# ScalarE makes the experts' whole silu, the attention drains in another order, and the last batch is prepared one part a step

### What is the reference?

```python
x = x + attention(layernorm(x))                  # 16 heads of 64, causal
h = layernorm(x)
scores = sigmoid(h @ gate_w.T)                   # 8 experts
cw = top4_weights(scores, scores + correction_bias)   # groups of 2, ties to the earlier, scaled by 2.5
g = einsum('nh,ehi->eni', h, Wg)
u = einsum('nh,ehi->eni', h, Wu)
y = einsum('eni,eih->enh', silu(g) * u, Wd)
out = x + einsum('enh,ne->nh', y, cw) + (silu(h @ Wg_s) * (h @ Wu_s)) @ Wd_s
```

### What was edited?

ScalarE writes the silu of the gates in place of their sigmoid, so VectorE has one product a step (ups times silu) in place of two, and one semaphore less. At the end of the attention ScalarE takes the heads between the last block's two exponentials, the last transposes move behind the first expert step, and step (0, 2) is issued ahead of the last projection. Batch 2's routing moves from a block on VectorE ahead of the experts into the steps up to (1, 3), except for six parts; batch 3's preparation and routing are spread one part a step over (0, 2) to (5, 3), with the transposes, copies and the write of weights shifted to match. Batch 2's logits come in two halves.

```diff
-LAST_UNITS = {0: ("turn", 4), 1: ("turn", 5), 3: ("logits", 2)}
+LAST_UNITS = {0: ("turn", 4), 1: ("turn", 5), 3: ("logits", 0), 4: ("logits", 1)}
...
-ROUTED.update({(31, 4): (2, 0), (31, 6): (2, 1)})
+ROUTED[31, 6] = (2, 0)
...
-                if g in (2, 6):
-                    write_rows(2 if g == 2 else 3)
+                if g in (4, 6):
+                    write_rows(2 if g == 4 else 3)
...
-                    if n == PAIRS - 1 and e in HIGH_T:
+                    if n == PAIRS - 1 and e in HIGH_T[:-1]:
...
+            low_T(len(HIGH_T) - 1)
...
-                    if (g, c) in ((3, 1), (3, 3)):
+                    if (g, c) in ((4, 1), (4, 3)):
...
                     exps(block, 0)
+                    if block == PAIRS * BLOCKS - 1:
+                        take_heads(n, 0)
                     exps(block, 1)
...
-                    if e == 7:
+                    if e == 7 and n < PAIRS - 1:
                         take_heads(n, 0)
...
-            take_T(end - 1, SECOND_T)
-
-            def sigmoid(g, c):
+
+            def silu(g, c):
...
-                nc.scalar.activation(sig[n % 4][0:rows, :], s_ps[k][0:rows, 0:HALF], ACT.Sigmoid).then_inc(f_sig, 1)
+
+                nc.scalar.activation(sig[n % 4][P - rows:P, :], s_ps[k][0:rows, 0:HALF], ACT.Silu).then_inc(f_silu, 1)
...
-                    sigmoid(g, c)
+                    silu(g, c)
                     if (g, c) == (0, 0):
+                        take_T(end - 1, SECOND_T)
+                    if (g, c) == (0, 1):
                         take_heads(PAIRS - 1, 1)
                     if (g, c) in ((0, 3), (0, 4)):
                         take_high(1 + c)
-                    if (g, c) == (0, 4):
+                    if (g, c) == (1, 2):
+                        deviations(TILES - TB, TILES, 5)
+                    if (g, c) == (2, 1):
                         take_weights(2, turned[0:E * TB, 0, 0:P])
-                    if (g, c) == (1, 1):
-                        deviations(TILES - TB, TILES, 5)
-                    if (g, c) == (2, 0):
+                    if (g, c) == (2, 4):
                         take_turned(6, turned[:, 0, :])
-                    if (g, c) == (2, 1):
+                    if (g, c) == (3, 1):
                         take_turned(7, turned[:, 1, :])
-                    if (g, c) == (2, 2):
+                    if (g, c) == (3, 2):
                         take_logits(3, turned[:, 0, :])
-                    if (g, c) in ((2, 3), (2, 4)):
+                    if (g, c) in ((3, 3), (3, 4)):
                         take_high(3 + c)
-                    if (g, c) == (5, 3):
+                    if (g, c) == (6, 0):
                         take_weights(3, turned[0:E * TB, 0, 0:P])
...
+            add(PAIRS - 1, 0)
 
             dve.wait_ge(t_ready[0], PAIRS * BLOCKS - 2)
-            nc.vector.memset(probs[2][0:I, :], 0.0).then_inc(f_padded, 1)
-            for i in range(2, 5):
-                route[i](2)
-            add(PAIRS - 1, 0)
-            for i in range(5, ROUTE_PARTS):
+            nc.vector.memset(probs[2][I:P, :], 0.0).then_inc(f_padded, 1)
+            for i in range(1, 7):
                 route[i](2)
 
             def activate(g, c):
                 n, k = g * CHUNKS + c, (g * CHUNKS + c) % 2
-                dve.wait_ge(f_sig, n + 1)
+                dve.wait_ge(f_silu, n + 1)
                 if c == KD:
-                    gates, ups, gated = s_ps[k][0:I, 0:HALF], s_ps[k][I:P, 0:HALF], sig[n % 4][I:P, :]
-                    nc.vector.tensor_tensor(gated, gates, sig[n % 4][0:I, :], ALU.mult).then_inc(f_silu, 1)
-                    into = actT[g % 2][KD][I:P, :]
+                    some, gated, into = slice(0, HALF), sig[n % 4][I:P, :], actT[g % 2][KD][I:P, :]
+                    rows = slice(I, P)
                     at_least(dve, f_down, (g - 1) * GT)
                 else:
-                    gates, ups, gated = s_ps[k][:, 0:HALF], s_ps[k][:, HALF:2 * HALF], sig[n % 4]
-                    nc.vector.tensor_tensor(gated, gates, gated, ALU.mult).then_inc(f_silu, 1)
-                    into = gated
+                    some, gated, into = slice(HALF, 2 * HALF), sig[n % 4], sig[n % 4]
+                    rows = slice(0, P)
                     dve.wait_ge(f_up, weighed_by(n))
-                dve.wait_ge(f_silu, n + 1)
-                nc.vector.tensor_tensor(into, ups, gated, ALU.mult).then_inc(f_act, 1)
+                nc.vector.tensor_tensor(into, s_ps[k][rows, some], gated, ALU.mult).then_inc(f_act, 1)
...
-            ROUTED_LAST = ((2, 3), (3, 1), (3, 2), (3, 3), (3, 4), (4, 1), (4, 2), (4, 3), (5, 1), (5, 2))
+            ROUTED_LATE = {(0, 0): ((2, 7),), (0, 1): ((2, 8),), (1, 2): ((2, 9),), (1, 3): ((2, 10),),
+                           (3, 3): ((3, 1),), (3, 4): ((3, 2),), (4, 1): ((3, 3),), (4, 2): ((3, 4),),
+                           (4, 3): ((3, 5),), (4, 4): ((3, 6),), (5, 1): ((3, 7),), (5, 2): ((3, 8),),
+                           (5, 3): ((3, 9), (3, 10))}
             for g in range(GROUPS_F):
                 for c in range(CHUNKS):
                     activate(g, c)
                     if g >= 2 and c == 0:
                         finish(g - 2)
-                    if (g, c) == (0, 0):
+                    if (g, c) == (0, 2):
                         add(PAIRS - 1, 1)
-                    if (g, c) == (0, 1):
+                    if (g, c) == (0, 3):
                         dve.wait_ge(added, 2 * PAIRS)
                         statistics(range(last_b, last_b + 4))
-                    if (g, c) == (0, 2):
+                    if (g, c) == (0, 4):
                         link(statistics(range(last_b + 4, TILES)))
-                    if (g, c) == (0, 3):
+                    if (g, c) == (1, 0):
+                        spread_sums(last_b, TILES)
+                    if (g, c) == (1, 1):
                         spread(last_b, TILES)
-                    if (g, c) == (1, 3):
+                    if (g, c) == (1, 4):
                         dve.wait_ge(std_ready, 5)
                         link(nc.vector.reciprocal(rstd[:, last_b:TILES], std[:, last_b:TILES]))
-                    if (g, c) in ((1, 3), (1, 4)):
-                        normalise_ffn(range(last_b + 4 * c - 12, last_b + 4 * c - 8), True)
-                    if (g, c) in ROUTED_LAST:
-                        route[1 + ROUTED_LAST.index((g, c))](3)
+                    if (g, c) in ((1, 4), (2, 1), (2, 2), (2, 3)):
+                        first = last_b + 2 * ((1, 4), (2, 1), (2, 2), (2, 3)).index((g, c))
+                        normalise_ffn(range(first, first + 2), (g, c) in ((2, 1), (2, 3)))
+                    for b, i in ROUTED_LATE.get((g, c), ()):
+                        route[i](b)
...
             project(PAIRS - 1, 0)
+            values(PAIRS * 4 - 2, True)
             transposes(end - 1, FIRST_T)
-            values(PAIRS * 4 - 2, True)
-            transposes(end - 1, SECOND_T)
             pe.wait_ge(exp_done, PAIRS * STEPS - 1)
             pe.wait_ge(w_low_ready, 1)
             step(0, 0)
+            transposes(end - 1, SECOND_T)
+            pe.wait_ge(exp_done, PAIRS * STEPS)
+            step(0, 1)
             values(PAIRS * 4 - 1, False)
             values(PAIRS * 4 - 1, True)
-            pe.wait_ge(exp_done, PAIRS * STEPS)
-            step(0, 1)
+            step(0, 2)
             pe.wait_ge(added, 2 * PAIRS - 1)
             project(PAIRS - 1, 1)
...
-                    if (g, c) not in ((0, 0), (0, 1)):
+                    if (g, c) not in ((0, 0), (0, 1), (0, 2)):
                         step(g, c)
                     if g == GROUPS_F - 1 and c == KD:
                         down(g - 1, GT - 2)
                         down(g - 1, GT - 1)
                     elif g > 0 and c > 0 and not (g == GROUPS_F - 1 and c == KD - 1):
                         down(g - 1, c - 1)
-                    if (g, c) == (0, 3):
+                    if (g, c) == (2, 0):
                         turn_weights(2, turned[0:E * TB, 0, 0:P])
-                    if (g, c) == (1, 4):
+                    if (g, c) == (2, 3):
                         pe.wait_ge(f_weight_T_taken, 3)
                         turn(6, turned[:, 0, :])
-                    if (g, c) == (2, 0):
+                    if (g, c) == (3, 0):
                         turn(7, turned[:, 1, :])
-                    if (g, c) == (2, 1):
+                    if (g, c) == (3, 1):
                         pe.wait_ge(f_T_wide, 8)
                         logits(3, turned[:, 0, :])
-                    if (g, c) == (5, 2):
+                    if (g, c) == (5, 4):
```

More of the change, by code:

```diff
@@ L273, in build @@
         f_up = sem("f_up")
-        f_sig = sem("f_sig")
         f_silu = sem("f_silu")
@@ L593, in _ @@
                         kind, i = LAST_UNITS[e]
-                        (take_turned if kind == "turn" else take_logits)(i, m_ps[:])
+                        if kind == "turn":
+                            take_turned(i, m_ps[:])
```

(33 more changed lines are left out.)

### Where does the old version spend its time?

How to read it: one execution, slowest core, us unless ns; L and a number is a source line. 1 busy time by engine, 2 the same in 40 slices (tenths; PEclk the granted TensorE clock), 3 DMA queues, 4 the chain that set the end, 5 groups by cost and what they waited for, 6 DMA issues and landing times.

```text
span 1238.7 us, 35988 instructions
## 1 busy us (share of the span) xinstructions
PE 1205.2 (97%) x14352; PEld 889.4 (72%) x14352; DVE 962.9 (78%) x1950; ACT 882.7 (71%) x1883; POOL 673.3 (54%) x814
## 2 busy tenths in 40 slices
PE   6999999999999999999999999999999999997989
PEld 3677777777777777777777777777776777775778
DVE  8877777777777777777887778888787787778785
ACT  4677777778777777777778777777777777774322
POOL 1666555555556556555555456555555565643453
PEclk9899999999999999999999999999999999999999
DMA  5221212112222222112112222112112222301313
GB/s 150 52 53 47 50 44 53 33 39 53 53 53 53 53 52 52 45 44 53 42 31 51 53 53 52 45 44 54 33 38 54 53 53 53 79 27 55 101 54 102
DMA packets 39173, 66.84 MB, mean 54 GB/s; under 512 B 8096, under 2 KB 18656, under 8 KB 39008
## 3 DMA queue, kind: packets, MB, share of 16 engines
q1 hardware_dynamic: 34768, 62.45, 20.2%
q10 hardware_dynamic: 4240, 2.10, 0.6%
HBM read 13.54 MB, written 2.23 MB: 13 GB/s over the span
## 4 chain that ended last, share of the span: by engine, by line
PE 90%; DVE 6%; ACT 2%; issue 1%; POOL 0%; DMA 0%; SPq 0%; DVEq 0%; ACTq 0%
PE s_ps L1031 31%; PE o_ps L1072 19%; PE turned L1047 14%; PE m_ps L996 10%; PE m_ps L987 10%; DVE neg_max L738 2%; PE m_ps L1228 1%; PE s_ps L1201 1%; PE s_ps L1203 1%; PE s_ps L1202 1%; PE o_ps L1228 1%; ACT probs L509 1%; DVE probs L917 1%; PE m_ps L1086 0%; DVE s_ps L744 0%
## 5 line engine op out<-in xcount | busy, mean ns | idle before, releaser
L738 DVE TENSOR_REDUCE neg_max<-s_ps 128x1 f32<-128x1024 f32 x512 | 621.1, 1213 | 231.2 <-PE s_ps L1031 231.0
L426 POOL TENSOR_SCALAR probs<-probs,rden 128x128 f32<-128x128 f32 (+7 forms) x512 | 376.0, 747 | 469.2 <-DVE rden L755 469.2
L518 ACT COPY probsT<-turned 128x128 f32<-128x128 f32 (+7 forms) x512 | 325.3, 635 | 202.6 <-PE turned L1047 201.5
L509 ACT ACTIVATE probs<-s_ps,neg_max 128x1024 f32<-128x1024 f32 (+7 forms) x512 | 380.2, 743 | 49.1 <-DVE s_ps L744 28.2
L1072 PE MATMUL o_ps<-probsT,v 128*64 128x128 f32 (+1 forms) x3456 | 294.2, 309 | 1.9 <-ACT heads L532 1.9
L1047 PEld LDWEIGHTS turned<-ident,probs 64*128 64x128 f32 x4608 | 204.4, 139 | 107.5 <-issue 70.6
L1072 PEld LDWEIGHTS o_ps<-probsT,v 128*64 128x64 f32 x3456 | 212.3, 137 | 95.4 <-issue 72.0
L1047 PE MATMUL turned<-ident,probs 64*128 64x64 f32 x4608 | 240.5, 228 | 2.3 <-POOL probs L426 2.3
L1031 PE MATMUL s_ps<-k_high_swap,q_high_swap 64*128 64x512 f32 x512 | 232.6, 454 | 2.9 <-ACT probs L509 2.6
L1031 PE MATMUL s_ps<-k_high,q_high 64*128 64x512 f32 x512 | 232.3, 454 | 3.0 <-ACT probs L509 2.6
L1031 PE MATMUL s_ps<-k_low_swap,q_high_swap 64*128 64x512 f32 x512 | 201.7, 394 | 0.0
(11 more groups left out here) (179 smaller groups left out, 1423.8 us busy)
## 6 DMA issues: line engine op xcount, KB each, us to landing
q_high_swap<-q_high SPq DMA_DIRECT2D x62, 256.0 KB, 3.5
q_low_swap<-q_low SPq DMA_DIRECT2D x62, 256.0 KB, 4.7
k_high_swap<-k_high SPq DMA_DIRECT2D x62, 128.0 KB, 2.2
k_low_swap<-k_low SPq DMA_DIRECT2D x62, 128.0 KB, 2.4
expert_w<-weight_rows SPq DMA_DIRECT2D x32, 128.0 KB, 3.0
probsT<-weight_rows SPq DMA_DIRECT2D x32, 128.0 KB, 3.0
out<-wqk ACTq DMA_DIRECT2D x7, 256.0 KB, 2.3
stream<-in_L_attn_x SPq DMA_DIRECT2D x3, 512.0 KB, 6.1
```

The costliest lines, as they stand in the source:

```text
L426: nc.gpsimd.tensor_scalar(pr[:, 0:(t + 1) * P], pr[:, 0:(t + 1) * P], rden[:, s % STEPS:s % STEPS + 1], 1.0, ALU.mult, ALU.mult).then_inc( ...
L509: nc.scalar.activation(probs[s % P_SLOTS][:, 0:(t + 1) * P], s_ps[k][:, 0:(t + 1) * P], ACT.Exp, bias=neg_max[:, s % STEPS:s % STEPS + 1], ...
L518: nc.scalar.copy(probsT[group % 2][:, row:row + t + 1, block % 2, :].rearrange("p j (r q) -> p r j q", r=2), turned[:, :, 0:(t + 1) * DH]. ...
L738: nc.vector.tensor_reduce(neg_max[:, s % STEPS:s % STEPS + 1], s_ps[k][:], AX.X, ALU.max, negate=True)\
```

### How fast was the old version?

| what | value |
|---|---|
| median of 3 runs | 1238.02 us (1236.45 to 1238.54) |
| profiled execution, its time and its span | 1240.46 us, 1238.7 us |
| PE, DVE, ACT, POOL busy | 97%, 78%, 71%, 54% of the span |
| chain that ended last | PE 90%, DVE 6%, ACT 2%, issue 1% |
| mean granted TensorE clock | 0.992 of full speed |

### What was predicted before the run?

The prediction took TensorE to bound the attention and, with stops for VectorE, to be the experts' longest engine. Its terms, 8.4 + 1.4 + 0.5 + 0.7 - 1.0 = 10.0 us, gave 1228.0 us, between 1223.5 and 1233.0.

### Faster or slower?

The edit saved 1.4% of the run time.

| | before | after |
|---|---|---|
| median | 1237.24 us (1236.33 to 1238.54, 4 runs) | 1220.22 us (1219.37 to 1221.22, 4 runs) |
| ratio | | 0.9859, 95% interval 0.9846 to 0.9871 |
| span of the profiled execution | 1238.7 us | 1219.4 us |
| mean granted clock there | 0.992 | 0.997 |

The account below looks back on a forecast made before the run.

Parts of the forecast that it names:

- The mechanism: Attention and experts' part: TensorE bounds the first and is the longest engine in the second, stopping wherever VectorE is late.
- The term for VectorE's stops: Experts' part: of 11.4 us that TensorE waits for VectorE, 3 us stay lost and 8.4 us come back.
- The term for the clock: Behind the stop for the last batch's weights: granted clock 0.86 over 12 us loses 1.7 us, 0.7 of it comes back.
- The charge for table loads: Around the sigmoid of batch 3's logits: ScalarE may load two tables, 1.283 us each, mostly hidden; 1 us charged.
- the new stops: Reordered drain and table loads: new stops, each followed by low clock, eat the gain, 1239 us; chance of slower 0.03.
- The term for the end of the attention: Attention's drain: taking the heads between the two exponentials gives back about 1.4 of TensorE's 1.9 us wait for ScalarE.
- the routing parts: Last pair and drain of the attention: routing parts leaving them give perhaps 0.5 us.

### Why the prediction had the way right and the size too small

**The mechanism was right.** The prediction said that TensorE bounds the experts' part and stops wherever VectorE is late, and so it was. The main cause of the 17.0 us is that VectorE lost 40 products of 0.69 us: with the silu alone the kernel took 1226.31 us against 1238.07, 11.8 us less, and the change without the silu gave 1233.43 us, 4.6 less. It is VectorE's time that counted, not the product's place between gates and buffer: with a product of constants added behind each step's signal, the changed kernel went back to 1233.56 us. What failed is the size of two terms of the sum (VectorE's stops and the clock), a term that was missing (the restarts), and a charge that did not arise (the table loads).

**The term for VectorE's stops was mis-sized.** The prediction saw 11.4 us of stops and kept 3 of them as lost, for group 0 and for the last routing parts. TensorE waited 0.4 us for VectorE after the change, so 11.0 us came back in place of 8.4. Ahead of the first down products 4.0 us of stops became 0.4: there VectorE had 1.4 us of products to TensorE's 1.4 us a step, and the change halves VectorE's. And for the last batch's weights TensorE did not wait at all, where it had waited 2.9 us.

**A stop costs more than the wait that a trace lists.** A restart in the kernel before:

```profile
1136.33 0.51 PE L1201 MATMUL s_ps<-q_high_swap,q_high 128*128 128x512 f32 x1 [0.60 <-DVE probs L917]
1136.67 0.40 PE L1202 MATMUL s_ps<-q_high_swap,q_low 128*128 128x512 f32 x1
```

The wait is counted from the end of the last product, 0.39 us after its start, where in a stream the next one would have started after 0.23; and behind the restart the next product starts after 0.34 us in place of 0.23. That makes 0.27 us a stop beside the wait. The spans agree: from the first down products on the two traces differ by 10.3 us, of which 7.5 are waits in five stops and 1.7 a stretch of low clock, and the 1.1 us left are some 0.2 a stop. In the experts' part nine stops of the kernel before became two. The prediction had no such term; at 0.25 us a stop it is some 1.8 us, an estimate worked out here and not measured by a run of its own.

**The term for the clock was too small.** It counted 0.7 us back behind one stop. The trace of the kernel before shows three stretches of about 3.4 us at half the clock (1.2 in place of 2.4 GHz) in its last 140 us. The windows in which they begin, with the granted clock as the third number from the end:

```profile
1102.00:1104.00 2.00, 2.00 (x18) 1.63 (x16) 0.58 (x2) 1.69 (x4) 0.00 (x0) 0.54 0.00 0
...
1122.00:1124.00 2.00, 2.00 (x30) 1.51 (x28) 1.93 (x4) 0.00 (x0) 2.00 (x2) 0.66 0.00 0
...
1204.00:1206.00 2.00, 2.00 (x9) 1.68 (x9) 0.79 (x2) 0.74 (x2) 0.00 (x0) 0.64 0.00 0
```

Two of them begin about 1 us after the end of a stop (1.92 us for the heads, 2.93 us for the weights). The trace after shows none there. Over all runs with a clock on record the mean granted clock was 0.9955 before (30 runs) and 0.9975 after (4 runs); of spans of 1236 and 1219 us that is a loss of about 5.6 and 3.0 us, so about 2.6 us of the 17.0. This is an estimate, good to 1 or 2 us, and not all of it need be the change's: the clock also falls in the attention, which the change leaves alone up to its end. In the first 100 us it was 0.95 in the trace before and 0.98 in the trace after, and the trace after has one more stretch of 3.4 us near 738 us. That stops and low clock go together was seen, but not each time. With one stop of 3.27 us put back by hand, the clock was at 0.57 over the 4 us around its end, and the kernel took 4.6 us more. With only the end of the attention changed, waits of 2.6 and 2.9 us had the full clock behind them, and with only the silu one of 2.1 us. The third stretch of the kernel before stood behind a run of narrow logits products and no stop; with these products in one piece again, the changed kernel showed no low clock there in its one trace, so what drew it stays open.

**The charge for table loads was wrong.** ScalarE does load two tables more, five in place of three at 1.283 us each, as foreseen. The Trainium skill says why in "ScalarE: Activation LUTs", section "Table sets: the hidden batching unit": tables come as named sets, and a call out of the active set costs a load; the trace agrees, with a load for the sigmoid of the last logits and one for the silu behind it. But ScalarE is idle for 39 us in front of the silus of 128x512, and TensorE shows no stop there: no wait of the 1 us charged is in the trace. Nor did the new stops arise that the prediction named as the way to a slower kernel; the longest wait of TensorE from 1100 us on is 0.4 us.

**The term for the end of the attention was right in the trace.** TensorE had waited 1.9 us there for ScalarE's copy of the heads, and 1.5 us of it came back (1.4 forecast). By time alone it can't be told: with only that order changed the kernel measured a ratio of 0.9989, 0.9976 to 1.0002. At full clock, with each span multiplied by its granted clock, it is an estimated 2.1 us.

Added up: 11.0 (stops) + 1.8 (restarts) + 1.5 (heads) + 2.6 (clock) = 16.9 us of 17.0, with nothing taken off for tables. The prediction had 8.4, nothing, 1.4, 0.7 and -1.0, and 0.5 for the routing parts, whose share no run isolates. That the sum comes so near is in part luck, as the clock's term is rough. The two traces alone close in the same way: their spans differ by 19.3 us, and the waits (11.0 and 1.5), the restarts (1.8) and three stretches of low clock of 1.7 each (5.1) make 19.4, which leaves nothing for the routing parts.

**What the rest of the change is worth.** Beside the silu, spreading the last batch's work and the new end of the attention gave 6.1 us more (1226.31 to 1220.22, from separate sets of runs), and 4.6 us without it. So neither does the other's work. With each span multiplied by its granted clock, an estimate, the silu alone is worth 8.1 us and the rest alone 3.0, of 14.9 for both: the two together give more than their sum. That was not what I held before the runs: I took a group's mean, 2.5 us a step for TensorE and 1.5 us and one part for VectorE, and expected the spread to hide most stops even with the sigmoid. It failed on the short steps. The shared expert's step has half the products for TensorE and a group's first step has no down products, while VectorE's work is the same in each, and with the sigmoid put back TensorE had 8.8 us of stops for VectorE.

### What carries over to other kernels?

Compare the engines step by step, not by their mean over a loop: the shortest step of the bounding engine is where the second engine makes it stop. When an engine off the bound loses work, first count all of the stops that it caused as gone, then add for each the restart, and behind the longer ones a possible stretch of low clock; keep back only what a named step still can't hide. And where a change of 2 us is to be told, look at the granted clock of each run beside its time, as the spans of the kernel before went with it from about 1234 us at 0.997 to 1239.9 at 0.993.

### What did the runs show of the hardware?

- The silu of 128x512 out of PSUM takes 600 ns, the sigmoid 598: the whole silu costs ScalarE no more than the part it made before, beside two table loads of 1.283 us. The Trainium skill says in "ScalarE: Activation LUTs", section "Step-by-step: what each stage is for", that the rate is the same for every function, and the trace agrees.
- A wait of TensorE well under 4 us can be followed by about 3.4 us at half the clock: the clock fell within 1.5 us of the end of waits of 1.92, 2.31, 2.93 and 3.27 us, and it did not after waits of 2.06, 2.57 and another 2.93 us. Once it fell with no wait ahead of it.
- One product more a step on VectorE with both operands in SBUF (719 ns) lengthened GpSimd's products beside it from about 1.3 to 1.6 us.
